# Attention values and row sums in one fp32 product per head, divided after a 32x32 block transpose

### What is the reference?

```python
probs = jax.nn.softmax(scores, axis=-1)
attn = jnp.einsum('bhqk,bhkd->bhqd', probs, v)
x = attn.transpose(0, 2, 1, 3).reshape(B, T, D) @ Wo
```

### What does the change do?

One product per head with a 32-column block of `vpad` (16 value columns, one column of ones, 15 of zeros) replaces the two; its result is written in 32-column blocks so that a 32x32 block transpose puts tokens on partitions. VectorE transposes the whole bank into SBUF, takes the reciprocal of the 16 columns of sums, multiplies 256 values and transposes them back into `att`. `att` then holds its columns in another order, which the reads of ScalarE and GpSimd undo. The bank is released by the first transpose. The transposes use the memory of weights already consumed (`raw`), so the first call of each attention waits for these. All eight calls of `idle_products`, 64 products, are gone.

```diff
-        ones_pad = sb("ones_pad", [P, 3 * DH])
...
-        rsum = {s: sb(f"rsum_{s}", [P, D]) for s in "AB"}
+        pvT = {s: raw[s, {"A": "p", "B": "v"}[s]][:, :, :].rearrange("p k n -> p (k n)") for s in "AB"}
+        rsum = {s: sb(f"rsum_{s}", [P, H]) for s in "AB"}
+        rows = {"A": sb("rows_A", [P, D]), "B": raw["B", "p"][:, 0, :]}
...
                 for s in "AB":
-                    nc.gpsimd.memset(vpad[s][n][:, :], 0.0).then_inc(sem("pool_consts"), 1)
+                    padded = vpad[s][n].rearrange("p (h w) -> p h w", w=32)
+                    nc.gpsimd.memset(padded[:, :, DH + 1:32], 0.0).then_inc(sem("pool_consts"), 1)
+                    nc.gpsimd.memset(padded[:, :, DH:DH + 1], 1.0).then_inc(sem("pool_consts"), 1)
                     nc.gpsimd.memset(negmax[s][n][:, :, :], 0.0).then_inc(sem("pool_consts"), 1)
...
-                nc.gpsimd.tensor_tensor(attT[s][b % 2][:, 1].rearrange("p k t -> p (k t)"), att[s][b % 2][:, :],
-                                        attT[s][b % 2][:, 0].rearrange("p k t -> p (k t)"), ALU.subtract)\
+                hi, lo = (attT[s][b % 2][:, x].rearrange("p k (q r) -> p q k r", q=NB) for x in range(2))
+                nc.gpsimd.tensor_tensor(lo, att[s][b % 2][:, :].rearrange("p (q k r) -> p q k r", q=NB, k=KT), hi, ALU.subtract)\
                     .then_inc(sem(f"{name}_attT_lo"), 1)
...
-                n = work_of(b, (s, "pv"))
-                act.wait_ge(sem(f"work{n}_free"), work_used(b, (s, "pv")) + 1)
+                act.wait_ge(sem(f"{s}_att"), b + 1)
...
-                nc.scalar.activation(attT[s][b % 2][:, 0].rearrange("p k t -> p (k t)"), att[s][b % 2][:, :], ACT.Copy)\
+                nc.scalar.activation(attT[s][b % 2][:, 0].rearrange("p k (q r) -> p q k r", q=NB),
+                                     att[s][b % 2][:, :].rearrange("p (q k r) -> p q k r", q=NB, k=KT), ACT.Copy)\
...
             def divide_by_sum(b, s):
+
                 dve.wait_ge(sem("pv_done"), 2 * (pv_used(b, s) + 1))
                 n = work_of(b, (s, "pv"))
-                nc.vector.reciprocal(rsum[s][:, :], work[n][:, D:2 * D]).then_inc(sem(f"{s}_rsum"), 1)
+                if b == 0 and s == "A":
+                    dve.wait_ge(sem("bp_hi"), 1)
+                    dve.wait_ge(sem("w2_lo"), 1)
+                if b == 0 and s == "B":
+                    dve.wait_ge(sem("w4_lo"), 1)
+                    dve.wait_ge(sem("w5_lo"), 1)
+                nc.vector.transpose(pvT[s][:, :], work[n][:, :]).then_inc(sem(f"work{n}_free"), 1)
+                dve.wait_ge(sem(f"work{n}_free"), work_used(b, (s, "pv")) + 1)
+                tokens = pvT[s][:, :].rearrange("p (n w) -> p n w", w=32)
+                nc.vector.reciprocal(rsum[s][:, :], tokens[:, :, DH]).then_inc(sem(f"{s}_rsum"), 1)
                 dve.wait_ge(sem(f"{s}_rsum"), b + 1)
+                nc.vector.tensor_tensor(rows[s][:, :].rearrange("p (n w) -> p n w", w=DH), tokens[:, :, 0:DH],
+                                        rsum[s][:, :].unsqueeze(2).to_broadcast([P, H, DH]), ALU.mult).then_inc(sem(f"{s}_rows"), 1)
+                dve.wait_ge(sem(f"{s}_rows"), b + 1)
                 if b >= 2:
                     dve.wait_ge(sem({"A": "A_attT_lo", "B": "C_attT_lo"}[s]), b - 1)
-                nc.vector.tensor_tensor(att[s][b % 2][:, :], work[n][:, 0:D], rsum[s][:, :], ALU.mult).then_inc(sem(f"work{n}_free"), 1)
+                nc.vector.transpose(att[s][b % 2][:, :], rows[s][:, :]).then_inc(sem(f"{s}_att"), 1)
...
             def probs_times_v(b, s, t):
 
                 bank = opened(b, (s, "pv"))[0] if t == 0 else work[work_of(b, (s, "pv"))]
-                if t == 0:
-                    pe.wait_ge(sem("ones_pad"), 3)
-                for weights in (vpad[s][b % 2], None):
-                    c0 = t * P + (0 if weights is not None else D)
-                    for e in range(2):
-                        for p in (2 * t, 2 * t + 1):
-                            k = units_before(b, s, p)
-                            pe.wait_ge(sem("probs"), k + 1)
-                            for c in range(2):
-                                h, strip = 2 * c + e, 2 * (p % 2) + c
-                                first = 32 * (HB * p + h) - DH * e
-                                columns = weights[:, first:first + 32] if weights is not None else ones_pad[:, DH * (1 - e):DH * (1 - e) + 32]
-                                last = nc.tensor.matmul(bank[32 * strip:32 * strip + 32, c0:c0 + P], columns,
-                                                        probs[:, k % SLOTS, h * P:(h + 1) * P],
-                                                        start=(t + e == 0 and weights is not None),
-                                                        stop=(t + e == 2 and weights is None))
+                blocks = bank[:, :].rearrange("m (q n r) -> m n q r", q=NB, n=NB)
+                for e in range(2):
+                    for p in (2 * t, 2 * t + 1):
+                        k = units_before(b, s, p)
+                        pe.wait_ge(sem("probs"), k + 1)
+                        for c in range(2):
+                            h, strip = 2 * c + e, 2 * (p % 2) + c
+                            first = 32 * (HB * p + h)
+                            last = nc.tensor.matmul(blocks[32 * strip:32 * strip + 32, 2 * t + e], vpad[s][b % 2][:, first:first + 32],
+                                                    probs[:, k % SLOTS, h * P:(h + 1) * P], start=True, stop=True)
                 last.then_inc(sem("pv_done"), 1)
...
-            def idle_products(n):
-
-                pe.wait_ge(sem("probs"), 2 * NB * N)
-                for i in range(8):
-                    nc.tensor.matmul(score[3][:, H * VW:512], ident16[:, :], split["A", "p"][:, 0, 0, 0:512 - H * VW], start=True, stop=True)
...
-            idle_products(0)
...
-            idle_products(7)
```

More of the change, by code:

```diff
@@ L814, in L_v @@
                 if b < 2:
-                    act.wait_ge(sem("pool_consts"), SMALL_CONSTS + 4 * (b + 1))
+                    act.wait_ge(sem("pool_consts"), SMALL_CONSTS + 6 * (b + 1))
                 take_v(b, "L")
@@ L1417, in maxima_L @@
                 if b < 2:
-                    dve.wait_ge(sem("pool_consts"), SMALL_CONSTS + 4 * (b + 1))
+                    dve.wait_ge(sem("pool_consts"), SMALL_CONSTS + 6 * (b + 1))
                 maximum(b, "L", pair)
@@ L2428, in _ @@
             E_hT1(5)
-            idle_products(1)
-            idle_products(2)
-            idle_products(3)
             E_hT0(5)
-            idle_products(4)
             C_xqT(7)
@@ L2440, in _ @@
             E_hT1(6)
-            idle_products(5)
-            idle_products(6)
             E_down(6)
             E_hT0(7)
-            idle_products(7)
             E_down(7)
```

### What does the profiler show before the change?

How to read it: one execution, slowest core, us unless ns; L and a number is a source line. 1 busy time by engine, 2 the same in 40 slices (tenths; PEclk the granted TensorE clock), 3 DMA queues, 4 the chain that set the end, 5 groups by cost and what they waited for, 6 DMA issues and landing times.

```text
span 235.0 us, 9101 instructions; the slowest of 8 cores (231.7 to 235.0 us)
## 1 busy us (share of the span) xinstructions
PE 210.8 (90%) x3742; PEld 150.2 (64%) x3742; DVE 197.6 (84%) x377; ACT 162.9 (69%) x380; POOL 146.7 (62%) x228
## 2 busy tenths in 40 slices
PE   0448879999999999999999999999999989998994
PEld 0337457777667766655878864866676665767682
DVE  1669999999997797996799967976899997897894
ACT  3659999878999858896569765746388767355240
POOL 8252876689999783569253941593468795493700
PEclk9999999999999999999999999999999999999999
DMA  5799974223310000000000000000000000000001
GB/s 87 193 252 284 309 190 89 64 50 79 83 30 3 3 4 3 3 4 3 3 22 6 4 3 0 27 3 3 25 0 6 3 3 3 0 25 0 22 3 67
DMA packets 15038, 11.50 MB, mean 49 GB/s; under 512 B 5843, under 2 KB 14100, under 8 KB 14998
## 3 DMA queue, kind: packets, MB, share of 16 engines
q1 hardware_dynamic: 14998, 10.93, 17.8%
HBM read 7.25 MB, written 1.05 MB: 35 GB/s over the span
## 4 chain that ended last, share of the span: by engine, by line
PE 44%; DVE 23%; ACT 11%; issue 8%; POOL 7%; DMA 3%; SPq 2%; ACTq 0%; POOLq 0%; DVEq 0%
PE work L1907 7%; PE work L1885 5%; PE work L1770 3%; DVE negmax_A L1325 3%; PE work L1746 3%; PE work L1911 3%; DMA bvc<-bv_a 3%; PE work L1727 3%; PE score L1865 3%; ACT probs L796 2%; PE work L1774 2%; DVE negmax_B L1325 2%; PE work L1931 2%; PE work L1751 2%; PE score L1809 2%
## 5 line engine op out<-in xcount | busy, mean ns | idle before, releaser
L796 ACT ACTIVATE probs<-score 128x512 f32<-128x512 f32 x64 | 34.9, 609 | 1.9 <-PE score L1865 1.9
L1907 PE MATMUL work<-wgu,biasT 128*128 128x512 f16 (+1 forms) x84 | 20.1, 362 | 0.6 <-DVE bias_q L1305 0.5
L1885 PE MATMUL work<-probs,ones_pad 128*32 128x128 f32 x512 | 20.2, 273 | 0.0
L1325 DVE TENSOR_REDUCE negmax_B<-score 128x8 bf16<-128x1024 f32 x16 | 19.1, 1216 | 0.9 <-PE score L1818 0.9
L1325 DVE TENSOR_REDUCE negmax_A<-score 128x8 bf16<-128x1024 f32 x16 | 18.9, 1218 | 0.6 <-PE score L1818 0.4
L749 ACT ACTIVATE bias_q<-work 128x256 f16<-128x256 f32 (+1 forms) x16 | 7.8, 493 | 10.8 <-PE work L1917 10.7
L1885 PEld LDWEIGHTS work<-probs,ones_pad 128*32 128x32 f32 x512 | 15.0, 110 | 0.0
L447 POOL TENSOR_TENSOR mlp<-mlp 128x704 f32<-128x704 f32 x7 | 11.7, 1677 | 5.1 <-ACT mlp L730 4.9
L447 POOL TENSOR_TENSOR biasT<-biasT 128x256 f32<-128x256 f32 x7 | 5.1, 727 | 15.0 <-DVE biasT L1263 15.0
L789 ACT ACTIVATE biasT<-work 128x256 f32<-128x256 f32 (+1 forms) x21 | 7.7, 368 | 9.7 <-PE work L1911 9.7
L1332 DVE RECIPROCAL rsum_A<-work 128x256 f32<-128x256 f32 x8 | 14.0, 1747 | 0.2 <-PE work L1885 0.2
(11 more groups left out here) (257 smaller groups left out, 692.3 us busy)
## 6 DMA issues: line engine op xcount, KB each, us to landing
bias_rows<-biasT SPq DMA_DIRECT2D x16, 64.0 KB, 2.8
raw_qk<-raw_v_A SPq DMA_DIRECT2D x16, 64.0 KB, 2.2
out<-outt SPq DMA_DIRECT2D x8, 128.0 KB, 1.7
ctxt<-ctx SPq DMA_DIRECT2D x1, 896.0 KB, 15.9
xt<-x SPq DMA_DIRECT2D x1, 768.0 KB, 9.2
mlp<-w_down SPq DMA_DIRECT2D x1, 704.0 KB, 10.3
mlp<-w_gate SPq DMA_DIRECT2D x1, 640.0 KB, 10.1
mlp<-w_up SPq DMA_DIRECT2D x1, 640.0 KB, 12.0
```

Source lines behind the costliest of these rows:

```text
L796: nc.scalar.activation(probs[:, k % SLOTS, :], score[p], ACT.Exp).then_inc(sem("probs"), 1)
L1325: nc.vector.tensor_reduce(negmax[OF[s]][b % 2][:, 2 * pair:2 * pair + 2, 0:HB], two.rearrange("p (b h t) -> p b h t", b=2, h=HB), AX_X, AL ...
L1885: last = nc.tensor.matmul(bank[32 * strip:32 * strip + 32, c0:c0 + P], columns, probs[:, k % SLOTS, h * P:(h + 1) * P], start=(t + e == 0 ...
L1907: nc.tensor.matmul(out2, xqT[b % 2][:, 0, k, :], wgu[:, wx, k, :, c0:c1], start=(k + wx == 0), stop=False)
```

### How fast was the old version?

| | before |
|---|---|
| median of 3 runs | 236.74 us (236.52 to 237.35) |
| the profiled execution, its own time | 236.83 us |
| span of its slowest core (core 1) | 235.0 us (cores 231.7 to 235.0) |
| TensorE (PE) busy | 210.8 us, 90% |
| VectorE (DVE) busy | 197.6 us, 84% |
| ScalarE (ACT) busy | 162.9 us, 69% |
| GpSimd (POOL) busy | 146.7 us, 62% |

### What was predicted before the run?

TensorE was taken as busy nearly without a gap from about 40 to 200 us, other engines near their limit. 236.7 - 5.9 - 0.6 - 0.8 = 229.4 us, with 1 us given back: 230.4 us, range 224.5 to 235.8.

### Faster or slower?

Change in run time: +3.7%.

| | before | after |
|---|---|---|
| time | 236.63 us (median of 4, 236.19 to 237.35) | 244.59 and 246.93 us |
| ratio to before | | 1.0368, 95% interval [1.0323, 1.0413] |
| the profiled execution, its own time | 236.83 us | 244.59 us |
| span of its slowest core | 235.0 us | 242.8 us |
| TensorE busy | 210.8 us | 201.3 us |

The change makes the kernel 3.7% slower, some 8.7 us; 230.4 us was forecast. (All four timed executions of the changed kernel give a median of 250.67 us; in two of them one die ran at a lower granted clock, and the ratio leaves these out.)

A forecast was written before the change was run, and what follows sets the result against it.

The forecast's parts named there:

- The new division takes 1785 ns and some 100 ns of hand-overs per call: VectorE's division: 2174 ns before, 1785 ns plus some 100 ns after; 0.3 us less per call, 4.6 us over 16 calls.
- The 0.6 us forecast for two calls on the chain: VectorE's division: two of its 16 calls stand on the chain of waits, so its saving there is 0.6 us.
- Halving the products of probabilities and values: TensorE, line 1885: holds 5% of the chain of waits, 11.8 us; halving it takes about 5.9 us off the path.
- 1 us given back for the tail: Tail: idle products filled TensorE there at granted clock 1.00; without them a clock fall is possible, not shown; 1 us added.
- 0.8 us saved by one group of idle products on the chain: TensorE: one group of eight idle products stands on the chain of waits; removing it saves 0.8 us.
- The strongest way to the other side: VectorE transposes take twice the estimate (18 us) and the tail's clock halves: about 240 us; slower in all had chance 0.09.

### Why was the prediction wrong?

The forecast was 230.4 us, faster; the kernel became 3.7% slower (1.0368 [1.0323, 1.0413]). Main cause: the new multiplication on VectorE reads both operands from SBUF, and in that form it waits until the GpSimd instruction that is running has ended. The 16 multiplications take 16.0 us instead of the 6.8 that the old ones took, the longest 3.07 us beside a GpSimd instruction of 3.15 us. Writing the 16 reciprocals to PSUM instead, so that one operand comes from there, brought all of them to 0.42 us and the kernel from 1.0368 to 1.0023 of the time before, 8.2 us; doing so for the call with the 3.07 us alone gave 3.8 us of it.

The Trainium skill, "SBUF — State Buffer", section "SBUF: two separate sides", says that VectorE and GpSimd share a pair of SBUF ports as "an exclusive lock, not a bandwidth split", which a VectorE operation with two SBUF inputs takes against a GpSimd operation that reads SBUF; whichever starts first keeps it for its whole instruction. By that rule a multiplication that starts while such a GpSimd instruction runs must end after it, whatever its own size, and the trace agrees: all 13 that did so ended 0.27 to 0.29 us after a GpSimd instruction. One that had started 0.06 us ahead of a GpSimd instruction took 0.43 us.

Point by point:

- *The new division takes 1785 ns and some 100 ns of hand-overs per call, 424 ns of it the multiplication, and so 0.3 us less than the old one.* This is the step that failed. The 424 ns were the duration of a multiplication with one operand in PSUM, taken for one with both in SBUF; it measured 1112 and 891 ns in the mean. The other terms held: 700 ns for the first transpose (684 forecast), 254 for the reciprocals (253), 446 for the transpose back (424). Where nothing held it up, in the last call, the whole division took 1.9 us from start to end (210.46 to 212.35 us), as forecast; and with the reciprocals in PSUM the division's instructions take 29.4 us in all, against 34.8 before the change. That brought no time, though: with the waits gone, the idle products back and each product of values issued twice, so that their number was the old one, the kernel took 1.0013 [0.9985, 1.0041] of the time before. The 0.6 us forecast for two calls on the chain doesn't show.
- *Halving the products of probabilities and values takes half of their 5% of the chain, 5.9 us, off the path.* Oversized. The share of the chain was read as what would be saved, but the chain moves to the next engine as soon as this one gets shorter. With the reciprocals in PSUM and the idle products back, issuing each product twice cost 0.83%, 2.0 us, for 14.8 us of TensorE. Between the doubled and the single products TensorE's share of the chain fell from 52% to 27%, and GpSimd's rose from 6% to 28%. The prediction named the other engines' limit as a reason to count no more than these 5.9 us, and subtracted nothing for it within them.
- *1 us given back for the tail, where the clock could fall without the 64 products that nothing reads.* Undersized. These products hold the granted clock at 1.00: without them TensorE stood idle and then ran at 1.2 GHz, and the gate and up products of the last sequence took 4.84 us instead of 2.78. Putting them back into the changed kernel gave 1.15%, 2.7 us; taking them out of the kernel before cost 1.63%, 3.9 us. That the clock was full early in the program at 2.60 of 5.00 us busy was weak evidence, for it was read on one core: in the same profile of the kernel before, on core 6, TensorE was busy 0.49 of 2 us at 16 to 18 us and the clock was 0.58 and 0.57 in the next two stretches of 2 us. The falls of the later kernels had stretches of 2 us with 0.11, 0.65, 1.10 and 1.19 us of work ahead of them.
- *0.8 us saved by one group of idle products on the chain.* No run shows it by itself; it is small beside what these products gave.
- *The strongest way to the other side, transposes at twice the estimate and half the clock in the tail.* The clock did fall in the tail, but the transposes took 700 and 446 ns; the main cause, the wait for GpSimd, was not among the rivals.

The Trainium skill, "TensorE: Matmul & The Clock Gate", section "What's actually happening", says that "the default state is throttled, and activity releases the throttle". The runs agree in this: the three falls of the changed kernel (near 75, 91 and 222 us) came behind stretches in which TensorE was busy 0.65, 1.10 and 0.11 of 2 us. The last went away when the idle products were put back, the other two when VectorE's waits were taken away.

The account, in steps that were each measured against the kernel before (1% is 2.37 us): without the idle products +1.63% (3.9 us); the single products and the new division, free of waits for GpSimd, from there -1.40% (-3.3 us); the waits for GpSimd with the falls of the clock that follow +3.45% (8.2 us); together 3.68%, 8.7 us. The sizes depend on the order: the idle products were worth 1.63% in the kernel before, 1.15% in the changed kernel and 0.93% in the one with the reciprocals in PSUM. Open is how the 4.3 us outside the one long wait divide between the other 15 waits and further falls of the clock.

### What carries over to other kernels?

Before sizing a VectorE operation from a row of the profile, see that its operands lie in the same memories: with two in SBUF it was held here for nearly the whole of a GpSimd instruction of 3.15 us, and moving a small operand to PSUM removed that. Look at the shortest and the longest of a group and not only at its mean, for such a wait shows as duration. Work taken off an engine that is 90% busy is worth no more than the distance to the next engine's path (here 2 us for 15), and where it opens holes in TensorE it can cost clock. Products that nothing reads can be load-bearing: look at what the granted clock does in the stretch after them before removing them.

### What did the runs show of the hardware?

- A multiplication of 256 fp32 values took 0.42 us with one operand in PSUM, even inside a GpSimd instruction of 3.17 us, and up to 3.07 us with both in SBUF; the 13 of 16 that started during a GpSimd instruction ended 0.27 to 0.29 us after one.
- It goes the other way as well: a GpSimd instruction on one column, which elsewhere in the changed kernel took as little as 0.26 us, took 2.90 us (29.65 to 32.55 us) beside two VectorE instructions with two SBUF inputs that ran from 29.60 to 32.50 us.
- One wait of 2.65 us beyond the operation's own time cost 3.8 us of kernel time; with it TensorE ran empty (0.65 of 2 us busy) and then at 1.2 GHz; with that wait gone TensorE was busy 3.98 of 4 us there, at full clock.
- VectorE's 32x32 transpose of fp32 took about as long as other instructions of its width: 700 ns for 512 columns from PSUM (a cast of 512 took 686), 446 ns for 256 from SBUF (a multiplication of 256 took 424). A reciprocal took 254 ns for 16 columns and 1750 for 256.
- Fp32 products of 128 columns into 32 output rows overlap: 64 of them took 1.88 us in the kernel before, 29 ns each, with a duration of 273 ns in the profile.
